# Later weight loads for slots 1 to 3 and more TensorE fillers at the start of a mixture-of-experts loop

## The edit

SyncE no longer waits for TensorE's progress (`pe_passed`) before the first weights of slots 1 to 3. GpSimd gets a semaphore, `pool_passed`, that it raises by one behind each of its first four gathers. SyncE waits for its third tick before W1 of slot 1 and for its fourth before W2 of slot 1. The loads of slots 2 and 3 follow without a wait of their own. TensorE runs 11 fillers instead of 9 ahead of tile 0, and two more between `turn` 0 and `up` 0.

```diff
+        pool_passed = sem("pool_passed")
...
             for t in range(SLOTS):
-                if t > 1:
-                    sp.wait_ge(pe_passed, t)
+                if t == 1:
+                    sp.wait_ge(pool_passed, SLOTS - 1)
                 e = sp.value_load(expert[0:1, bass.ds(t, 1)], min_val=0, max_val=EX - 1)
                 load_w1(e, t)
                 if t == 1:
-                    sp.wait_ge(pe_passed, t)
+                    sp.wait_ge(pool_passed, SLOTS)
                 load_w2(e, t)
...
             for t in range(SLOTS):
                 gather(t)
+                pool.sem_inc(pool_passed, 1)
...
-            def keep_busy(scratch):
-
-                for _ in range(BUSY):
+            def keep_busy(scratch, count=BUSY):
+
+                for _ in range(count):
                     pe.matmul(scratch, ident[:, :], ident[:, :], start=True, stop=True)
 
-            keep_busy(pA[1][:, 0:P])
+            keep_busy(pA[1][:, 0:P], 11)
...
             turn(0, 0, 16)
+            keep_busy(pA[1][:, 0:P], 2)
             up(0, 0, LOAD1)
             turn(1, 1, 16)
```

## The program it belongs to

```python
def reference(x, ...):
    h = _L0_tok_ref(x, embed_table, proj_up)            # embed_table[ids] @ proj_up.T
    h = h + _L0_attn_ref(_layernorm(h), Wq, ...)        # linear attention: no softmax
    h = h + _L0_ffn_ref(_layernorm(h), Wg, ...)
    return h

def _L0_ffn_ref(x, Wg, bg, We, be, W1, b1, W2, b2, Wp, bp, gamma, beta):
    pg = softmax(einsum('bsd,dg->bsg', x, Wg) + bg);        gw, gi = top_k(pg, 2)
    pe = softmax(einsum('bsd,gde->bsge', x, We) + be);      ew, ei = top_k(pe, 1)
    h = gelu(einsum('bsd,gedh->bsgeh', x, W1) + b1, approximate=False)
    oe = einsum('bsgeh,gehf->bsgef', h, W2) + b2
    # ... the chosen expert of each of the two chosen groups, weighted by ew * gw, summed
    y = einsum('bsd,df->bsf', out, Wp) + bp
    return layernorm(y) * gamma + beta
```

## The kernel as it stood

| | us |
|---|---|
| time, median of 3 runs (lowest to highest) | 312.95 (310.79 to 314.04) |
| the profiled execution's own time | 310.46 |
| its span | 308.6 |
| mean granted TensorE clock | 0.887 |
| PE busy | 250.0 (81% of the span) |
| PE `up` products, line 1221, and idle before them | 93.7, 1.3 |
| PE `down` products, line 1234, and idle before them | 85.9, 1.0 |
| granted clock in 92 to 94, 96 to 98, 104 to 108, 112 to 120 us | 0.50, 1.00, 0.50, 1.00 |
| DMA share in 94 to 96, 96 to 98, 112 to 120 us | 1.13, 1.20, 1.14 |
| PE `turn` 1 starts, first products of `up` 1 start | 103.66, 105.40 |

### One profiled run, no edit

How to read it: one execution, slowest core, us unless ns; L and a number is a source line. 1 busy time by engine, 2 the same in 40 slices (tenths; PEclk the granted TensorE clock), 3 DMA queues, 4 the chain that set the end, 5 groups by cost and what they waited for, 6 DMA issues and landing times.

```text
span 308.6 us, 8710 instructions
## 1 busy us (share of the span) xinstructions
PE 250.0 (81%) x3013; PEld 231.1 (75%) x3013; DVE 131.7 (43%) x491; ACT 117.7 (38%) x436; POOL 125.0 (41%) x152
## 2 busy tenths in 40 slices
PE   8305999972056899999999999999999999858970
PEld 7202877650045899999999999999999899846750
DVE  7103058888883513532333332233332233213696
ACT  4002245574060224444433344324443334416960
POOL 5770005526506224456665556554444533120000
PEclk9855589996557599999999999999999999998996
DMA  4310002432459999947882922879249621019222
GB/s 78 75 26 5 2 0 64 114 80 52 104 106 213 230 226 260 231 105 213 219 205 73 220 75 88 199 156 281 80 117 235 169 58 51 25 37 344 80 78 103
DMA packets 55034, 39.20 MB, mean 127 GB/s; under 512 B 30130, under 2 KB 52164, under 8 KB 55012
## 3 DMA queue, kind: packets, MB, share of 16 engines
q1 hardware_dynamic: 50004, 26.51, 36.7%
q0 software_dynamic: 5008, 12.43, 14.4%
HBM read 30.36 MB, written 8.55 MB: 126 GB/s over the span
## 4 chain that ended last, share of the span: by engine, by line
PE 53%; issue 14%; DVE 9%; POOL 7%; ACT 7%; another core or an unknown queue 5%; DMA 3%; POOLq 0%; SPq 0%; DVEq 0%; ACTq 0%
PE pA L1221 20%; PE pY L1234 17%; POOL y_rows L505 3%; POOL xg L499 3%; PE pA L1157 2%; PE pY L1085 2%; PE pX L1208 2%; PE pY L1141 2%; DVE ys L1010 2%; PE pY L1142 2%; ACT ys L642 1%; DVE ys L1015 1%; DMA xg<-x_rows,token_of 1%; PE pY L1165 1%
## 5 line engine op out<-in xcount | busy, mean ns | idle before, releaser
L651 ACT ACTIVATE hT<-pA,b_s 128x128 f32<-128x128 f32 x234 | 64.6, 375 | 113.8 <-PE pA L1221 71.3
L1221 PE MATMUL pA<-xs,W_s 64*128 64x128 f32 x1404 | 93.7, 283 | 1.3 <-issue 1.2
L1221 PEld LDWEIGHTS pA<-xs,W_s 64*128 64x128 f32 x1404 | 88.4, 195 | 1.6 <-issue 1.6
L1234 PE MATMUL pY<-W_s,hT 64*128 64x192 f32 x936 | 85.9, 323 | 1.0 <-DVE yo L974 1.0
L1234 PEld LDWEIGHTS pY<-W_s,hT 64*128 64x128 f32 x936 | 78.4, 187 | 1.2 <-issue 1.1
L505 POOL DMA_INDIRECT y_rows<-yo,dest_of x39 | 38.6, 990 | 77.5 <-DVE yo L974 77.5
L972 DVE COPY yo<-pY 128x192 f32<-128x192 f32 x39 | 13.9, 358 | 111.1 <-PE pY L1234 108.7
L499 POOL DMA_INDIRECT xg<-x_rows,token_of x41 | 40.1, 979 | 22.9 <-issue 9.4
L462 POOL TENSOR_SCALAR x<-h,mu,rs 128x192 f32<-128x192 f32 x16 | 16.5, 1037 | 37.9 <-DVEq L842 29.6
L945 DVE COPY xs<-pX 128x192 f32<-128x192 f32 x82 | 25.3, 350 | 9.3 <-PE pX L1208 6.3
L1157 PE MATMUL pA<-PcT,lowT 128*128 128x384 f32 x16 | 8.2, 600 | 16.7 <-ACT lowT L540 16.1
(11 more groups left out here) (241 smaller groups left out, 281.8 us busy)
## 6 DMA issues: line engine op xcount, KB each, us to landing
W_s<-in_L_ffn_W_dram SPq DMA_DIRECT2D x30, 288.0 KB
W_s<-in_L_ffn_W_dram SPq DMA_DIRECT2D x15, 576.0 KB
x_rows<-x SPq DMA_DIRECT2D x16, 192.0 KB, 2.8
ys<-y_rows SPq DMA_DIRECT2D x8, 384.0 KB, 6.2
out_dram<-ys SPq DMA_DIRECT2D x8, 192.0 KB, 1.9
xg<-x_rows,token_of POOLq DMA_INDIRECT x41
y_rows<-yo,dest_of POOLq DMA_INDIRECT x39
emb<-n_L_tok_embed_table_dram,ids POOLq DMA_INDIRECT x16
```

The lines of the kernel that those rows point to most:

```text
L651: ins = nc.scalar.activation(hT[v][:, j * P:(j + 1) * P], units(v, j), ACT.Gelu, bias=b1_s[u][:, j:j + 1])
L1221: mm = pe.matmul(units(v, n * HB + j), W1_s[u][rows, g, j * P:(j + 1) * P], xs[v][rows, g, :], start=(g == 0 and j == 0), stop=(g == DG - ...
L1234: mm = pe.matmul(pY[n][:, 0:D], hT[v][rows, j * P:(j + 1) * P], W2_s[u][rows, j, :], start=(j == 0), stop=(j == HC - 1))
```

## A guess before measuring

The prediction put TensorE on the path, its pace set by the DMA engines and the granted clock. Of gains of 1.3 + 1.9 + about 4 us it kept 3 us, giving 309.9 us, in 306.5 to 314.5.

## On the chip

Run time went up by 1.2%.

| | before | after |
|---|---|---|
| median of 25 runs (lowest to highest), us | 313.07 (308.83 to 319.85) | 316.40 (312.95 to 320.25) |
| the profiled execution's own time, us | 310.46 | 314.30 |
| its span, us | 308.6 | 312.4 |
| mean granted clock | 0.887 | 0.869 |
| PE idle before the `up` products, us | 1.3 | 3.8 |

The changed kernel is slower: its time is 1.0123 of the time before, with a 95% interval of 1.0086 to 1.0159. The ratio leaves out executions far above the fastest, so it is not the quotient of the two medians. I had predicted 309.9 us, and at most 314.5. The two profiled executions differ by 3.8 us, a little more than the medians.

A forecast was written before the change was run, and what follows sets the result against it.

The forecast's parts named there:

- The first gather lands 1.3 us sooner without slot 1's weights beside it: Loop's head: the first gather, sharing the DMA engines only with slot 0's weights, lands near 97.1 us, some 1.3 us sooner.
- The clock stays up, and the first up projection gains 1.9 us: Tile 0: with two more fillers TensorE hardly idles, the clock probably stays up, and the 4.21 us up projection gains 1.9.
- As much again for each further product, about 4 us for the two that follow: Up projections after tile 0: 1.9 us gained on each at full rate, if its weights are there; about 4 us for two.
- W1 of slot 1 goes out at 97.6 us, behind the third gather's issue: Loads at the loop's head: slot 1's first weights move from 90.66 us to behind the third gather, whose issue ends at 97.56.
- Tile 1 is projected near 103 us instead of 105.4: Tile 1: slot 1's 0.59 MB beside about 0.6 MB of gathers takes 5.6 us from 97.6, so its up projection starts near 103.
- Of 1.3 + 1.9 + about 4 us I keep 3 us by tile 3: Start, first up projection and next two products: 3 us of their gains remain by tile 3, carried to the end.
- The way to the other side: TensorE, waiting from 100.5 to 103 us for slot 1's weights, loses the clock, then waits for slots 2 and 3: 316 us.

## Review

### Why the prediction was wrong

I forecast 309.9 us and a gain, if a probable one only. The kernel took 316.40 us, 1.2% more than before. **The main cause is the wait ahead of the first W1 load of slot 1.** Because of it the DMA engines moved 0.41 MB from 94 to 98 us where they had moved 0.83, and the up projection of tile 3 began later, waiting for its weights. Added alone to the kernel before, this wait made the time 1.0121 of it (95% interval 1.0002 to 1.0239; 1.0056 by the medians). Taken out of the changed kernel alone, with everything else of the change left in, it left 1.0029 (0.9959 to 1.0099; 1.0033 by the medians). The change's waits without its fillers gave 1.0182 (1.0078 to 1.0286), its fillers without its waits 1.0025 (0.9965 to 1.0085). Over all executions of these four kernels and of the kernel before beside them, holding the load back cost 1.8 us (about 0.5 to 3.1).

Point by point:

- *The first gather lands 1.3 us sooner without slot 1's weights beside it.* Right. From the first gather's start to the turn of tile 0 it was 4.5 to 4.8 us in the four profiles of kernels that issue the load at once. It was 3.3 in three of the four profiles that hold it back, and 3.7 in the changed kernel, whose fillers ended only at 97.15 us and held tile 0 up. I had put their end at 96.8, but four rows of 0.2 us behind 96.35 give 97.15. The Trainium skill, "Trainium Kernel Development and Optimization", section Key Constraints, says that transfers issued from SyncE's, ScalarE's and GpSimd's queues all run on the same 16 engines and interleave; by that rule a gather slows down beside a weight load, and these traces agree.
- *The clock stays up, and the first up projection gains 1.9 us.* Right in kind. The clock was full from 98 to 104 us, where before it was at half from 100 on (and 0.76 over 98 to 100), and the product took 2.78 us instead of 4.21, a gain of 1.4.
- *As much again for each further product, about 4 us for the two that follow.* Too large from the start, and it did not come. In the kernel before, the up projection of tile 1 took 4.11 us, but that of tile 2 already took 2.24, at full clock. At most 1.9 us could be won there. In the changed kernel the clock fell back (0.57 over 104 to 108 us), and the two took 3.81 and 2.28 us, 0.3 less in all.
- *W1 of slot 1 goes out at 97.6 us, behind the third gather's issue.* Wrong by 2.2 us in the favourable direction, 0.6 of it because the expert list, from which the loads and gathers follow, was written earlier in this trace. It went out at 95.44, before the third gather's own row begins at 96.04.
- *Tile 1 is projected near 103 us instead of 105.4.* Right in direction, but less than half of the size. It was 103.91 us, and 0.57 of the 1.5 us gained is the earlier expert list, so 0.9 us were won where 2.4 had been forecast.
- *Of 1.3 + 1.9 + about 4 us I keep 3 us by tile 3.* **This is the step that failed.** I had written myself that from tile 1 on the weights set the pace and that the engines' idle time is paid back there. I then still let TensorE's gains through. In the kernel before, tile 3 already idled 0.39 us before its up projection: its start was set by the arrival of its weights, not by TensorE. A gain of TensorE's ahead of such a point does not move it. In the profile of a kernel with the same code up to there, full clock brought tile 2 forward by 2.4 us; TensorE then idled 2.86 us instead of 0.39, and tile 3 began at the same 30.5 us behind the expert list. Weights that go out later do move it. From 94 to 98 us 0.42 MB went out later, 2.0 us at 213 GB/s. Over eight profiles tile 3 began on average 2.2 us later, counted from the expert list, in the four kernels that hold W1 back (32.6 us) than in the four that do not (30.4). In the changed kernel's own profile it was 31.6 against 30.5 before, and TensorE idled 1.56 and 0.93 us for the weights of tiles 2 and 3. In place of a gain of 3 us by tile 3 there was a loss of 1 to 2.
- *The way to the other side: TensorE waits for slot 1's weights, loses the clock, then waits for slots 2 and 3, 316 us.* I had given any slowdown a chance of 0.15. The waits for slots 2 and 3 came. For slot 1 TensorE waited little: between the turn of tile 1 and its up projection at 103.91 it idled 1.08 us for the tokens of tile 2 and 0.80 most likely for slot 1's weights. The lost clock explains nothing of the loss: it averaged 0.57 from 104 to 108 us, where the kernel before stood at half from 100 to 108. That the time came so near to my 316 us is luck in part, as the loop's head shows only 1 to 2 us of it.

What stays open is the size. Up to tile 3 the delay is 1.1 us in this pair of profiles and 2.2 on average over eight, and the medians differ by 3.3. In the changed kernel's profile the last stage, which the change leaves alone, took 38.9 us against 35.2. There the clock stood at half until 288 us instead of 280, and a load of the stage's rows landed 1.8 us later behind the last scatter. With TensorE kept busy there in both kernels, that stage took 40.2 and 40.1 us, and the changed kernel was still slower, by 1.8 us of the medians and 2.7 of the spans. So the head probably holds the larger part. The remaining 1 to 2 us may be the last stage or the scatter of the runs: over the six profiles without these added fillers the stage took 35.2, 36.5 and 37.6 us with the load at once and 37.9, 38.6 and 38.9 with it held back. No run told whether the delay at the head causes that.

### What to carry to other kernels

Before taking a load out of the way of a small urgent transfer, look for the first place behind it where the compute engine idles for a load, however short (0.39 us here). If there is one, the DMA engines set the pace up to it, and a pause in their work is paid there. To estimate how much, add up the bytes that no longer move (GB/s by window, before and after) and divide by the rate of the stretch. Here that gave 2.0 us, and 1.1 to 2.2 were measured. A gain on the compute engine ahead of that place counts only as far as it is larger than what the loads leave idle.

### What the runs showed of the hardware

- A GpSimd semaphore tick written behind an indirect DMA does not say that the DMA is issued, as far as the DMA's row in the trace shows its issue. SyncE's load, waiting for the third tick, started at 95.44 us, 0.6 us before the third gather's row began at 96.04. With the one wait added to the kernel before it was 96.71 against 97.32, again 0.6. With W1 of slot 1 issued at once, W2 of slot 1, which waits for the fourth tick, went out at 95.62, 2.1 us before the fourth gather's row at 97.70.
- The issue of the same load can take SyncE several times as long. The two halves of W1 of slot 3 took 4.80 us in the changed kernel, with the weights of slots 1 and 2 issued just ahead of them, where those of slot 1 took 1.40.
- The same nine fillers and the same last stage met a different clock from run to run: it was back at full from 280 us in the kernel before and from 289 us in the changed one. The stage took between 35.2 and 38.9 us over six profiles whose code is the same there. The Trainium skill, "TensorE: Matmul & The Clock Gate", Part 1, says that how many matmuls run at the lower clock varies from run to run of one kernel; these profiles, of six kernels that differ only at the loop's head, fit that but do not prove it.
- Filling TensorE's idle time is not free when the count is too high. With 42 fillers in place of nine around the wait for the loop's end, the last stage took 40 us instead of 35 to 39.
